# Attention with a gated FFN: the order of the last unit's scores, of k in the odd units, and of the bias turn at the start

**Trace summary.** How to read it: one execution, slowest core, us unless ns; L and a number is a source line. 1 busy time by engine, 2 the same in 40 slices (tenths; PEclk the granted TensorE clock), 3 DMA queues, 4 the chain that set the end, 5 groups by cost and what they waited for, 6 DMA issues and landing times.

```text
span 1943.3 us, 32013 instructions
## 1 busy us (share of the span) xinstructions
PE 1925.0 (99%) x10696; PEld 1684.9 (87%) x10728; DVE 1466.1 (75%) x3414; ACT 1283.6 (66%) x2975; POOL 421.9 (22%) x247
## 2 busy tenths in 40 slices
PE   8999999999999999999999999999999999999998
PEld 7888888888888888888888888888888888888886
DVE  6888988788776767777787667777777776676776
ACT  5777756666666666666776666666676666666664
POOL 1111112211532211122261221111235112211113
PEclk9999999999999999999999999999999999999999
DMA  6545355454654344453555543454546454433432
GB/s 190 182 141 166 108 177 157 119 156 149 190 172 147 117 120 143 147 161 114 164 167 175 155 125 109 142 152 147 153 146 180 135 160 136 126 103 116 138 103 97
DMA packets 223930, 281.01 MB, mean 145 GB/s; under 512 B 15488, under 2 KB 185008, under 8 KB 223792
## 3 DMA queue, kind: packets, MB, share of 16 engines
q1 hardware_dynamic: 219632, 265.64, 45.8%
q0 software_dynamic: 4160, 13.63, 2.1%
HBM read 181.30 MB, written 97.91 MB: 144 GB/s over the span
## 4 chain that ended last, share of the span: by engine, by line
PE 96%; DVE 1%; DMA 1%; ACT 1%; SPq 1%; issue 0%; DVEq 0%; ACTq 0%
PE q_ps L412 12%; PE q_ps L413 12%; PE q_ps L414 12%; PE k_ps L412 6%; PE k_ps L413 6%; PE o_ps L412 6%; PE k_ps L414 6%; PE o_ps L413 6%; PE o_ps L414 6%; PE z_ps L414 4%; PE z_ps L412 4%; PE z_ps L413 4%; PE scores_ps L412 3%; PE scores_ps L414 3%; PE scores_ps L413 3%; PE z_ps L473 1%
## 5 line engine op out<-in xcount | busy, mean ns | idle before, releaser
L724 ACT ACTIVATE probs<-probs,least 128x128 f32<-128x128 f32 (+3 forms) x512 | 282.7, 553 | 224.7 <-DVE least L1241 222.5
L412 PE MATMUL q_ps<-wv_hi,xT_hi 128*128 128x256 f32 x1008 | 294.6, 292 | 0.0
L414 PE MATMUL q_ps<-wv_hi,xT_lo 128*128 128x256 f32 x1008 | 284.4, 282 | 0.0
L413 PE MATMUL q_ps<-wv_lo,xT_hi 128*128 128x256 f32 x1008 | 284.4, 282 | 0.0
L807 POOL TENSOR_TENSOR wo_lo<-raw_qk,wo_hi 128x1024 fp32r<-128x1024 f32 x32 | 76.9, 2403 | 922.6 <-ACT wo_hi L636 797.1
L807 POOL TENSOR_TENSOR wqk_lo<-raw_qk,wqk_hi 128x1024 fp32r<-128x1024 f32 x64 | 160.3, 2505 | 506.5 <-ACT wqk_hi L628 497.8
L741 ACT ACTIVATE probs<-probs,rowinv 128x128 f32<-128x128 f32 (+3 forms) x512 | 245.0, 555 | 0.2 <-DVE rowinv L1253 0.2
L1194 DVE TENSOR_TENSOR pT_lo<-turned,pT_hi 128x512 fp32r<-128x512 f32 x254 | 187.0, 768 | 76.3 <-ACT pT_hi L706 76.3
L1214 DVE STREAM_TRANSPOSE turned<-probs 128x128 f32<-128x128 f32 x762 | 241.2, 373 | 0.6 <-ACT probs L741 0.5
L1241 DVE CUSTOM_DVE_ANT_0 probs<-scores_ps,mask 128x128 f32<-128x128 f32 (+3 forms) x512 | 224.0, 487 | 6.6 <-issue 0.2
L412 PE MATMUL q_ps<-xT_hi,wqk_hi 128*128 128x512 f32 x512 | 208.0, 406 | 0.2 <-DVE v_lo L1019 0.2
(11 more groups left out here) (166 smaller groups left out, 4504.2 us busy)
## 6 DMA issues: line engine op xcount, KB each, us to landing
turned_rows<-turned SPq DMA_DIRECT2D x127, 640.0 KB, 2.9
turned<-turned_rows SPq DMA_DIRECT2D x508, 160.0 KB, 3.2
raw_qk<-in_L_attn_W_Q_dram SPq DMA_DIRECT2D x64, 256.0 KB, 3.9
raw_qk<-in_L_attn_W_K_dram SPq DMA_DIRECT2D x64, 256.0 KB, 4.4
raw_v<-in_L_attn_W_V_dram SPq DMA_DIRECT2D x32, 512.0 KB, 5.6
raw_qk<-in_L_attn_W_O_dram SPq DMA_DIRECT2D x32, 512.0 KB, 5.1
xn<-in_L_attn_x_dram SPq DMA_DIRECT2D x9, 1024.0 KB, 8.2
gate<-in_L_attn_x_dram SPq DMA_DIRECT2D x6, 1024.0 KB, 8.7
```

The costliest lines, as they stand in the source:

```text
L412: nc.tensor.matmul(ps, left_hi, right_hi, start=first, stop=False, skip_group_check=True)
L413: nc.tensor.matmul(ps, left_hi, right_lo, start=False, stop=False, skip_group_check=True)
L414: return nc.tensor.matmul(ps, left_lo, right_hi, start=False, stop=last, skip_group_check=True)
L724: e = nc.scalar.activation(probs[:, cols], probs[:, cols], ACT.Exp, bias=least[:, i:i + 1], scale=-1.0, accum_out=rowsum[:, i:i + 1])
```

**Starting point.**

| what | us |
|---|---|
| median of 3 runs (lowest, highest) | 1942.92 (1942.88, 1943.24) |
| the profiled execution | 1945.14 |
| its span | 1943.3 |
| TensorE busy / VectorE / ScalarE / GpSimd | 1925.0 / 1466.1 / 1283.6 / 421.9 |
| the first twelve q products | 15.63 to 20.80 |
| the first twelve k products | 20.80 to 23.59 |
| first v product starts | 23.59 |
| first q_lo written by VectorE | 22.13 to 22.88 |
| scores of the last unit start | 1917.27 |
| last `xn` sum of VectorE ends | 1939.89 |

**Reference program.**

```python
xn = _layernorm(x)                                    # x: (8, 512, 512) f32
q = einsum('bpd,hde->bphe', xn, W_Q) + b_Q            # 16 heads of 128; k and v alike
scores = einsum('bqhe,bkhe->bhqk', q, k) / sqrt(128)
attn = softmax(where(causal, scores, -1e5))
z = einsum('bkhe,bhqk->bqhe', v, attn)
s = einsum('bqhe,hed->bqd', z, W_O) + b_O
g = silu(fp8_quant_dequant(xn) @ fp8_quant_dequant(weight).T + bias)
return x + s * g
```

**Change tried.** Start: the transpose of the bias rows goes from in front of q's products to behind them, and the warming transposes in front of q are 16 instead of 5. All odd units: TensorE makes k in front of the out tiles, and VectorE adds those tiles (`add_tiles`) behind k's lo part. End: the last unit's scores are made in unit 126, behind z of unit 125 and ahead of the out tiles, with buffers of its own for its turned probabilities (`xT_hi`, `xT_lo`, `half_y`) and its z (`scores_ps`); z of unit 126 is made behind the turn of the last probabilities, and ScalarE and VectorE follow that order. GpSimd's code is as it was.

```diff
+        last_z_ps = scores_ps[:, 0:SEQ]
+        last_z_blocks = last_z_ps.rearrange("p (i a c) -> p a i c", a=QB, c=B)
+        last_pT_hi, last_pT_lo = (x[:].rearrange("p k t -> p (k t)")[:, 0:QB * PT_SPLIT * B].rearrange("p (a c) -> p a c", a=QB)
+                                  for x in (xT_hi, xT_lo))
...
             for t in range(TT):
                 front(0, t, t + 1)
-            pe.wait_ge(bias_loaded, 48)
-            nc.tensor.transpose(z_ps[:, 0:3 * HEADS], bias_rows[0:3 * HEADS, :], ident[0:3 * HEADS, 0:3 * HEADS]).then_inc(bias_turned, 1)
-            keep_warm(5)
+            keep_warm(16)
             pe.wait_ge(xT_lo_done, TT)
             pe.wait_ge(wqk_lo_done, 1)
             project_qk(0, 0, 0)
+            pe.wait_ge(bias_loaded, 48)
+            nc.tensor.transpose(z_ps[:, 0:3 * HEADS], bias_rows[0:3 * HEADS, :], ident[0:3 * HEADS, 0:3 * HEADS]).then_inc(bias_turned, 1)
             project_qk(1, 0, 0)
...
-                for k in range(4):
+                for k in range(3 if last else 4):
...
-                        if last and k == 2:
-                            for i in range(2):
-                                project_out(0, i, count + 1 + i, heads=(0,))
-                            pe.wait_ge(z_lo_done, u)
-                            for i in range(2):
-                                project_out(0, i, count + 1 + i, heads=(1,))
-                            return
...
+                    if tile is not None:
+                        pe.wait_ge(half_y_done, tile + 1)
+                    project_qk(1, nh, nb)
                     if h == 1 and not first or k == 3:
                         out_tiles()
-                    if more:
-                        if tile is not None:
-                            pe.wait_ge(half_y_done, tile + 1)
-                        project_qk(1, nh, nb)
                     if not (first and k == 0):
...
                         weigh_v(u - 1, pb, ph, owner * 4 + 2 * pb + 2)
+                    if last and k == 2:
+                        pe.wait_ge(max_done, (u + 1) * TT)
+                        scores(u + 1)
...
                     if h == 0 and not (first and k == 0):
                         out_tiles()
+                    if last and k == 2:
+                        for t in range(2, TT):
+                            project_out(0, t, n * 8 + 1 + t)
...
             turn_last_probs(4 * n - 1)
...
+            weigh_v(4 * n - 2, 1, 0, (n - 1) * 4 + 4)
+            weigh_v(4 * n - 1, 1, 1, (n - 1) * 4 + 4, last_z_blocks, (last_pT_hi, last_pT_lo, last_pT_last))
             pe.wait_ge(z_lo_done, 4 * n - 1)
-            for t in (2, 3):
-                project_last_out(t, 0)
-            weigh_v(4 * n - 1, 1, 1, (n - 1) * 4 + 4)
-            for t in range(2):
-                pe.wait_ge(acc_done, n * 8 - 5 + t)
+            for t in range(TT):
+                if t < 2:
+                    pe.wait_ge(acc_done, n * 8 - 5 + t)
                 project_last_out(t, 0)
```

On ScalarE, behind unit 126:

```diff
+            exponentials(u)
+            scale(u)
+            split_turned(u - 1)
+            act.wait_ge(gate_done, TILES)
             for piece, (c0, c1) in enumerate(PT_PIECES):
...
-            split_z(u, HEADS - 1, 1, 1)
+            split_z(u - 1, HEADS - 2, 1, 0)
+            split_z(u, HEADS - 1, 1, 1, last_z_ps)
```

On VectorE, in each unit and behind unit 126:

```diff
+                    if last and k == 2:
+                        gate_sum(TT + 2)
...
-                    if h == 1 and not first or k == 3:
-                        add_tiles()
...
                     if more:
                         rest_qk(1, u + 1, next_head)
+                    if h == 1 and not first or k == 3:
+                        add_tiles()
...
-                    if last and k == 2:
-                        last_batch_before(range(TT + 2, GT))
...
+            u, made = PAIRS * 4 - 1, PAIRS * 8 - 8
+            least_of(u)
+            add_out(0, made + 1, None)
+            invert(u)
+            add_out(1, made + 2, None)
+            gate_sum(TT + 3)
+            add_out(2, made + 3, None)
+            rest_turned(u - 1)
+            add_out(3, made + 4, None)
             for piece, (c0, c1) in enumerate(PT_PIECES):
...
+            rest_z(u - 1, HEADS - 2, 1, 0)
+            dve.wait_ge(batch_gated, 2)
+            for t in range(TT + 2, GT):
+                ins = nc.vector.tensor_tensor(xn[:, t, :], xn[:, t, :], acc[:, t, :], ALU.add)
+            link(ins)
```

More of the change, by code:

```diff
@@ L157, in attention_gated_ffn @@
         z_blocks = z_ps[:].rearrange("p (i a c) -> p a i c", a=QB, c=B)
+        last_z_ps = scores_ps[:, 0:SEQ]
+        last_z_blocks = last_z_ps.rearrange("p (i a c) -> p a i c", a=QB, c=B)
+        last_pT_hi, last_pT_lo = (x[:].rearrange("p k t -> p (k t)")[:, 0:QB * PT_SPLIT * B].rearrange("p (a c) -> p a c", a=QB)
+                                  for x in (xT_hi, xT_lo))
+        last_pT_last = half_y[:, 0:P].rearrange("p (a c) -> p a c", a=QB)
         ffn_turned_ps = [ps[:].bitcast(BF16).rearrange("p (k o) -> p k o", k=2) for ps in (k_ps, z_ps)]
@@ L175, in attention_gated_ffn @@
         ffn_quant, ffn_turned, ffn_w_ready = sem("ffn_quant"), sem("ffn_turned"), sem("ffn_w_ready")
+        batch_gated = sem("batch_gated")
         first_sums, last_sums, last_stored = sem("first_sums"), sem("last_sums"), sem("last_stored")
@@ L460, in turn_last_probs, with weigh_v @@
                     last.then_inc(pT_made, 1)
-            def weigh_v(u, b, h, v_count):
+            def weigh_v(u, b, h, v_count, blocks=z_blocks, parts=(pT_hi, pT_lo, pT_last)):
                 pe.wait_ge(pT_lo_done, u * 2 + 2)
                 pe.wait_ge(v_lo_done, v_count)
-                if not (isinstance(u, int) and u == 0):
+                if not (isinstance(u, int) and (u == 0 or u == PAIRS * 4 - 1)):
                     pe.wait_ge(z_lo_done, u)
@@ L469, in weigh_v, with project_out @@
                     right_hi, right_lo = (p[:, :, PT_AT[j] * B:PT_AT[j + 1] * B].rearrange("p a (i c) -> p a i c", c=B)
-                                          for p in (pT_hi, pT_lo))
-                    product(z_blocks[:, :, j:, :], v_hi[:, b, j, h * E:(h + 1) * E], v_lo[:, b, j, h * E:(h + 1) * E],
+                                          for p in parts[0:2])
+                    product(blocks[:, :, j:, :], v_hi[:, b, j, h * E:(h + 1) * E], v_lo[:, b, j, h * E:(h + 1) * E],
                             right_hi, right_lo, j == 0, False)
-                last = nc.tensor.matmul(z_blocks[:, :, TT - 1, :], v_last[:, b, h * E:(h + 1) * E], pT_last[:],
+                last = nc.tensor.matmul(blocks[:, :, TT - 1, :], v_last[:, b, h * E:(h + 1) * E], parts[2][:],
                                         start=False, stop=True, skip_group_check=True)
                 last.then_inc(z_made, 1)
-            def project_out(b, t, count, heads=(0, 1)):
-                if 0 in heads and not (isinstance(count, int) and count <= 2):
+            def project_out(b, t, count):
+                if not (isinstance(count, int) and count <= 2):
                     pe.wait_ge(acc_done, count - 2)
-                for h in heads:
+                for h in range(2):
                     rows = slice(t * P, (t + 1) * P)
@@ L483, in project_out @@
                                    wo_hi[:, h, :], wo_lo[:, h, :], h == 0, h == 1)
-                if 1 in heads:
-                    last.then_inc(o_made, 1)
+                last.then_inc(o_made, 1)
             def ffn(tile):
@@ L544, in pair @@
                         ffn(tile)
-                    more = not (last and k == 3)
-                    if more:
[L547 to L556, removed]
+                    nb, nh = ((k + 1) % 4) // 2, (k + 1) % 2
+                    if k == 3:
+                        pe.wait_ge(wqk_lo_done, n * 2 + 3)
+                        if next_group is not None:
+                            pe.wait_ge(xT_lo_done, next_group * GT + TT)
+                    if k == 0:
+                        pe.wait_ge(wqk_lo_done, n * 2 + 2)
+                    pe.wait_ge(v_lo_done, 1 if first and k == 0 else n * 4 + 2 + k)
+                    project_qk(0, nh, nb)
                     def out_tiles():
@@ L562, in out_tiles @@
                         count = n * 8 + (k - 2) * 2
-                        z_unit = u - 1 if h == 0 and not (last and k == 2) else u - 2
+                        z_unit = u - 1 if h == 0 else u - 2
                         pe.wait_ge(z_lo_done, z_unit + 1)
@@ L566, in out_tiles @@
                             pe.wait_ge(xT_lo_done, group_count(n) + GT)
-                        if last and k == 2:
-                            for i in range(2):
-                                project_out(0, i, count + 1 + i, heads=(0,))
-                            pe.wait_ge(z_lo_done, u)
-                            for i in range(2):
-                                project_out(0, i, count + 1 + i, heads=(1,))
-                            return
                         for i in range(2):
```

(83 more changed lines are left out.)

**Predicted.** The prediction took TensorE to set the time through the middle, busy 868.97 of 870 us. From 1942.9 it took 2.9 at the start and 3.0 at the end, odd units 0: 1937.0 us, between 1934.5 and 1940.0.

**Effect.** Change in run time: +0.19%.

| | median us | runs | lowest to highest |
|---|---|---|---|
| before | 1941.67 | 22 | 1940.34 to 1944.78 |
| changed | 1945.56 | 22 | 1944.56 to 1948.07 |

The ratio is 1.0019, with a 95% interval of 1.0013 to 1.0025: the change makes the kernel 3.9 us slower. The profiled execution took 1945.57 us (span 1943.7), near its kernel's median. That of before took 1945.14, 3.5 us above its kernel's median and above all 22 of these runs.

The account below looks back on a forecast made before the run.

Parts of the forecast that it names:

- I count 0 for all odd units.: Middle, all odd units: k ahead of the out tiles only moves the same matmuls about, so 0 us change.
- VectorE's sums wait for the same engine anyway: Middle: VectorE's sums still wait for TensorE; at most the last microsecond of idle time could go.
- The way to slower: Middle: later sums hold VectorE's queue, TensorE stalls 0.1 us in each of 128 units, 13 us, 1950; slower 0.05.
- The start, "-2.9": Start: q begins earlier at full clock, k ends near 19.3 instead of 23.6, v starts 2.9 us earlier.
- the 13.6 of the prediction: Start: the first q product begins at about 13.6 us instead of 15.63, at full clock.
- q_lo would bind v: Start: VectorE writes the first q_lo after its statistics, near 20.7 us, and the v products need it.
- the 2 us named for that case: Start: a 1.4 us gap before v that lowers the clock again would cost about 2 us.
- The end, "-3.0 instead of -4.3": End: TensorE's last product ends about 4.3 us earlier, but the stores follow GpSimd's sums: 3.0 us gained.
- GpSimd sets a limit: End: GpSimd's kept-tile sums aren't moved; their release comes only about 1 us earlier, with two 1.3 us sums still queued.
- the forecast 1936.7: End: GpSimd's last two sums, of 1.3 us each, end near 1936.7 us.

**Why the prediction was wrong.**

The prediction was 1937.0 us, 5.9 us below the 1942.9 it started from and 4.7 below the 1941.67 that before takes over 22 runs; the changed kernel takes 1945.56, 3.9 above. The main cause is one piece of the change: VectorE's two sums of the out tiles behind k's lo part, in the odd units of the first pairs. With that piece alone, made in all odd units, the kernel took 1945.19 us where before took 1941.85, and with the old order put back in the first four pairs only, all else changed, it took 1942.12 us. By the profiled executions the 3.9 us add up, as an estimate, from 3.2 between units 3 and 10, 0.4 from there to unit 126, 1.4 at the start (33.7 us to VectorE's first reciprocal of the row sums, against 32.2 as the mean of three executions with the old start at full clock) and -1.1 at the end, against an old end at the lower clock.

**"I count 0 for all odd units."** This step failed and turned the sign. It was read from the stretch from 1000 to 1870 us, where TensorE is busy 868.97 of 870 us before and after, and was carried over to pairs that aren't like it. In the first four pairs VectorE also does the statistics and is busy 35.00 of 40 us from 60 to 100. In unit 3 the sums filled a gap in which VectorE has to wait for ScalarE (0.45 and 0.56 us idle once they are gone) and are now done while v_lo is due, for which TensorE had already waited 0.22 us in the kernel before; now it waits 1.42. From unit 3 to unit 10 the changed kernel takes 105.1 us instead of 101.9. The argument that VectorE's sums wait for the same engine anyway didn't hold there: in unit 3 of the kernel before they started at 79.69 us, straight behind the turn of the probabilities and without a wait, so that moving them left a hole in front and put 1.28 us of work ahead of v_lo.

**The way to slower** was named with the right mechanism, sums that hold VectorE's queue so that TensorE stalls, but as 0.1 us in each of 128 units, 13 us in all. It is two stalls of 1.42 and 1.79 us, in units 3 and 9, and next to nothing elsewhere: from unit 10 to unit 126 the changed kernel takes 0.4 us more.

**The start, "-2.9".** The step was that q's products start earlier and at full clock once the bias rows are turned behind them. It counted from one profiled execution, in which the bias rows came after a wait of 2.67 us and the clock fell to its lower level, 1.2 GHz, for q's products. In three other executions with the old start the wait was 1.65 to 1.9 us, the clock stayed at 2.4 GHz, and VectorE's first reciprocal of the row sums stood at 32.0 to 32.5 us instead of 35.6. The new start has it at 33.5 to 33.7 in all four executions that were profiled. Nor was the execution that was read a usual one: its mean granted clock was 0.997, and of 54 other runs of the kernel before two had as low a one (1944.51 and 1945.78 us), while the four at 1.000 took 1939.61 to 1941.07. So it saves 2.0 us against that one execution and costs 1.1 to 1.6 against the others, since q_lo comes at 20.65 us, where one of the three had it at 18.74. With the start alone changed the kernel took 1942.79 us against 1942.37 for before. Even against the execution that was read, 0.9 us are missing: q began at 14.25 us instead of the 13.6 of the prediction, as x was ready later in this execution, and v at 21.55 instead of 20.7. That q_lo would bind v was foreseen. The gap in front of v was 1.16 us and didn't lower the clock, so the 2 us named for that case weren't due.

**The end, "-3.0 instead of -4.3".** The step was that TensorE's end gains 4.3 us and GpSimd's sums of the kept tiles hold the stores to 3.0. That GpSimd sets a limit was right: with two sums of VectorE left out, the last z_lo came 2.3 us earlier and the end didn't move. The size was off. From the last common unit to the end the changed kernel takes 33.2 us instead of 34.3, 1.1 us less. GpSimd's release came 0.3 us earlier instead of 1 (1925.67 against 1924.40, less the 1.55 us by which the changed kernel comes later to unit 126), because the probabilities of unit 126 came back from their round trip through DRAM only then (ScalarE waited 0.83 us for them, and VectorE's lo parts 1.02 us for ScalarE). One of GpSimd's sums then took 1.63 us instead of 1.30 beside VectorE's, so that the last kept tile started no earlier at all, and GpSimd's last sums ended at 1937.6 (1939.17 less 1.55) instead of the forecast 1936.7. And VectorE's last two sums took 3.33 us instead of 1.78, as the first of them now lies beside GpSimd's last two, and ended 1.2 us after GpSimd. The 1.1 us themselves are the lower clock of the old end, as far as one execution shows in which the clock stayed up: with the old end it took 33.2 us as well.

**What stays open.** The wait in unit 9 is 1.79 us in the changed kernel and 0.60 with VectorE's piece alone. ScalarE waited there 1.55 us for the turned probabilities (0.20 before), whose loads were issued 6.13 us after their store instead of 4.91; what delayed that store among the loads of weights and x wasn't tried. With the odd units alone changed, units 10 to 126 took 1.6 us more than before, in the changed kernel 0.4; 1.2 of the 1.6 lie between units 60 and 68, one wait of TensorE of 0.54 us among them, but the cause wasn't tried. And no run had TensorE's part of the odd units without VectorE's; it can be read only from 1945.28 us with both and 1945.19 with VectorE's alone, 2.9 and 3.3 us above the kernel before in their own sets of runs.

**What to carry to other kernels.**

Before an operation is moved in an engine's queue, read every kind of stage that it stands in, not only the one that lasts longest: two units of 128 decided this change. An operation that stands where its engine would otherwise wait for another one is free, and moved behind that wait it delays whatever is due next. It costs as much of its time as that has none to spare: of 1.25 us of sums 1.2 in unit 3, where TensorE waited for v_lo already, and 0.1 in unit 7, where v_lo had had 0.81 us of idle time in front of it. How full the engine is doesn't decide it by itself, for the fullest of the first sixteen units, 13, lost nothing. And a gain that is read from one profiled execution needs that execution's time set beside the kernel's median: here it lay 3.5 us above, and its low clock at the start was most of the gain that the start was to bring.

**What the runs showed of the hardware.**

VectorE's sum of two SBUF tensors of 128x512 f32 took 0.685 to 0.694 us alone and 1.78 to 1.84 us beside GpSimd's sums of the same kind, which took 1.28 to 1.30 us and some of them 1.63 to 1.66 there; sums of VectorE with one operand in PSUM took 0.69 us beside them. In the changed kernel (duration ns min/median/max) and, for the same sums with GpSimd idle, in the kernel before:

```profile
L1357 DVE TENSOR_TENSOR xn<-xn,acc x2: 1776/1806/1836, 1929.2 to 1931.0; 128x512 f32<-128x512 f32 x2
```

```profile
L1187 DVE TENSOR_TENSOR xn<-xn,acc x4: 685/690/694, 1901.8 to 1917.6; 128x512 f32<-128x512 f32 x4
```

The Trainium skill, in "SBUF — State Buffer", section "SBUF: two separate sides", says that VectorE and GpSimd share a pair of ports under an exclusive lock, which an operation of VectorE with two SBUF inputs contends for with GpSimd's, and which the one that starts first holds for its whole length. The traces agree with it: 0.69 us of VectorE's sum and 1.3 of GpSimd's make 2.0, about the 1.8 that VectorE's takes there, and the sums that read PSUM aren't slowed.

The granted clock fell to its lower level behind waits of TensorE of 2.67 us (start of the kernel before) and of 2.28, 2.23 and 2.27 us (the old order of the end, in three executions), but not behind one of 2.25 us in a fourth, nor behind any of 1.9 us or less; the wait before the very first matmul is left aside. At the end a wait of about the same length went with a tail of 34.2 to 34.4 us in three executions and of 33.2 us in the other.
